# A rewritten table of stage times: another order inside the passes and other counts of one-column matmuls between them

## The chip, the cores and the metric

One Trainium2 chip; the program runs on all eight cores, each on its own share of the batch (no traffic between cores). The metric is the device time in microseconds (us) of the slowest core. The engines are called PE (TensorE matmul), PEld (its weight loads), DVE (VectorE), ACT (ScalarE), POOL (GpSimd) and SP (SyncE, which only issues transfers here).

## The reference

The input x is (4, 256, 128). A cross-attention block of 16 heads comes first, then a transformer of six layers whose attention is local (windows of 32 tokens, each sees itself and the window before it), both added to x through a tanh gate.

```python
x = x + tanh(g_xattn) * cross_attention(layernorm(x), ctx, ctx, mask)
h = layernorm(x)
for i in range(6):                                        # DEPTH
    h = attn_layer(shift_tokens(h), Wqkv[i], qs[i], ks[i], Wo[i]) + h
    h = ffn_layer(shift_tokens(h), ln_g[i], ln_b[i], W1[i], b1[i], W2[i], b2[i]) + h
x = x + tanh(g_ffn) * h
# attn_layer: qkv = x @ Wqkv; q, k = l2norm(.) * scale, turned by cos/sin tables; 16 heads of 64
#             softmax(8 * q k^T over 64 keys) v, then @ Wo
# ffn_layer:  layernorm, (a, gate) = xn @ W1 + b1, then (a * gelu(gate)) @ W2 + b2
# shift_tokens: the second half of the channels comes from the token before
```

## The kernel before

Each core holds half of one sequence plus a carry, 256 tokens in eight slots of 32 tokens. The first 46 us are the cross attention, which the change does not touch. What follows is the stack of six layers, cut into 13 **passes**. A pass (layer, group) works on a group of slots: (0,0), (0,1), (0,2), then (1,1), (1,2), (2,1) and so on to (5,2); group 1 is MIDDLE, group 2 is LAST. A pass (l,1) needs the result of (l-1,1) only, and (l,2) needs (l-1,2) and the keys of (l,1), so two chains of passes run interleaved on the same engines.

Each pass is a chain of **stages**, each a small function for one engine:

- PE: `fill` (QKV projection of a slot, L733), `turn_qk` (transposes, L750), `scores` (L766, L774), `values` (L801), `out_project` (L823), `centre` and `variance` (L840, L847), `gate` and `up` (L859), `down` (L877).
- ACT: `take` and `take_values` (copy what fill made, L995 and L1005), `square` (L1015), `inverse_norms` (a Ln and an Exp, L1021 and L1024), `copy_qkT` (L1034), `exponents` (an Exp for each half of the scores, L1041), `copy_attT` (L1047), `square_x1` (L1065), `deviation` (a Ln and an Exp, L1054 and L1056), `gelus` (three chunks, L1072), and two stages that only load a function table: `load_gelu` (L1059) and `load_exp` (L1076, the table that has both Ln and Exp).
- DVE: `square_sums` (L1247), `sines` (L1259), `unit` (L1268), `shift` (maximum and subtraction of the scores, L1278 and L1280), `sums` (L1289, L1291), `weigh` (L1297), `turn_probs` (L1303), `add_x1` (L1318), `normalise` (L1327, L1331), `inner` (L1340), `new_x` (L1347, which lets the next layer's `fill` start).
- POOL: `cosines` (L562), `rotate` (L571), `tables` (L541).

Nothing is scheduled at run time. `STARTS` gives each pass a start and `WHEN[stage]` gives each part of a stage a time after it. `ORDER` sorts the parts of one stage by that sum, and `run` emits on each engine all its stages, sorted by the same sum. The numbers are no waits: they only fix the order in which each engine's in-order queue is written. Who waits for whom is done with semaphores, whose counts follow from `PLACE`, so each order computes the same.

Two things follow from that. A function table that an ACTIVATE needs and that is not the one last loaded in the queue's order is loaded by an ACT_TABLE_LOAD which the build puts in by itself, straight ahead of that ACTIVATE. It bears no wait; the wait stands on the ACTIVATE behind it. In the program before, the stages `load_gelu` and `load_exp` stand where every Ln, Exp and Gelu finds its table, so no such load is put in among the passes. Second, at the end of `down`, `SPACERS[at]` one-column matmuls of zeros go to PE (L881), whose result nobody reads.

```python
ORDER = {name: sorted(((STARTS[at] + WHEN[name][SEQUENCE.index(at)][part], at, part) ...)) for name in WHEN}
turns = sorted((when, list(WHEN).index(name), name, at, part) for name in stages for when, at, part in ORDER[name])
for _, _, name, at, part in turns:
    stages[name](at, part)
```

SP loads each layer's weights ahead; w_qkv is double buffered, and w_o, w_1 and w_2 wait for the last use in the layer before.

Of the kernel before, what the change touches and what calls it, by code (L numbers as in the profile page):

```python
# [125 lines left out]
STARTS = {(0, 0): 0, (0, 1): 3.66, (0, 2): 12.209, (1, 1): 39.553, (1, 2): 65.511, (2, 1): 85.949, (2, 2): 106.208,  # L126
          (3, 1): 124.597, (3, 2): 142.286, (4, 1): 159.975, (4, 2): 178.849, (5, 1): 197.359, (5, 2): 212.353}
WHEN = {
    "fill": [[0, 0.9, 2.54], [0, 1.2, 2.89, 5.65, 8.149], [0, 0.9, 2.566, 11.001, 13.811],
# [10 lines left out]
    "square": [[2.87, 3.51], [1.8, 3.53, 4.82], [5.976, 6.616, 7.256], [5.83, 6.47, 7.11, 10.794, 12.091],  # L140
               [1.8, 3.09, 5.315], [2.65, 3.29, 6.397, 7.739], [2.65, 3.29, 6.606], [2.65, 3.29, 4.707],
               [2.65, 3.29, 4.707], [2.65, 3.29, 4.707], [2.65, 3.29, 6.606], [1.8, 3.09, 6.485], [1.8, 3.09, 5.66]],
    "sines": [[1.8, 2.92], [2.15, 4.91, 7.23], [1.826, 9.363, 13.071], [2.68, 8.054, 8.744, 10.814, 12.194],
              [2.775, 7.01, 8.39], [2.967, 3.657, 6.397, 7.777], [3.176, 3.866, 6.606], [2.167, 3.816, 6.826],
              [2.167, 3.816, 6.826], [2.167, 3.816, 4.707], [3.176, 3.866, 6.606], [3.055, 3.745, 6.485],
              [1.8, 3.18, 5.709]],
    "cosines": [[1.8, 4.51], [3.56, 6.27, 8.98], [3.141, 5.851, 7.131], [1.8, 4.737, 6.017, 11.374, 12.654],
                [1.8, 4.805, 6.085], [1.8, 3.08, 6.94, 8.22], [1.8, 3.08, 6.94], [1.8, 3.08, 5.65],
                [1.8, 3.08, 5.65], [1.8, 4.51, 5.79], [1.8, 3.08, 6.94], [1.8, 3.09, 6.95], [1.8, 3.09, 5.66]],
    "rotate": [[3.22, 5.93], [4.98, 7.69, 10.4], [4.561, 10.617, 13.811], [3.42, 8.794, 10.084, 13.934, 15.224],  # L150
               [3.515, 7.75, 9.13], [4.36, 5.65, 9.5, 10.79], [4.36, 5.65, 8.36], [4.36, 6.93, 8.22],
               [4.36, 6.93, 8.22], [3.22, 7.07, 8.36], [4.36, 5.65, 8.36], [4.37, 5.66, 8.37], [4.37, 6.94, 8.23]],
# [1310 lines left out]
```

How the kernel before makes its waits and increments, by code:

```python
        def wait(engine, signal, at, part=None):  # L431
            engine.wait_ge(signal.sem, signal.after(at, part))
# [1 line left out]
        def wait_layer(engine, signal, layer):  # L435
            engine.wait_ge(signal.sem, max(signal.after((layer, g)) for g in range(3) if ASKED.get((layer, g))))
# [27 lines left out]
        @block.sync  # L465
# [6 lines left out]
            def load_qkv(layer):  # L472
                if layer >= 2:
                    sp.wait_ge(fill_mm.sem, max(fill_mm.after((layer - 2, g)) for g in range(3) if (layer - 2, g) in FILLED))
                for part in range(3):
                    cols = slice(INNER * part, INNER * part + INNER)
                    sp.dma_start(w_qkv[:, layer % 2, cols], Wqkv[layer][:, cols]).then_inc(w_loaded[part][layer % 2], 16)
# [17 lines left out]
            load_qkv(0)
            load_out(0)
            load_ffn(0)
            load_qkv(1)
            for layer in range(1, DEPTH):
                if layer + 1 < DEPTH:
                    load_qkv(layer + 1)
                load_out(layer)
                load_ffn(layer)
            sp.wait_ge(fin_done, 2)
            sp.dma_start(out[0:P - CARRY, :], x_out[CARRY:P, 0, :]).then_inc(stored, 16)
            sp.wait_ge(fin_done, 4)
            sp.dma_start(out[P - CARRY:STORED, :], x_out[:, 1, :]).then_inc(stored, 16)
            sp.wait_ge(stored, 32)
# [1 line left out]
        @block.gpsimd  # L511
# [16 lines left out]
                                        ALU.mult, ALU.add).then_inc(xq_rest, 1)  # L528
            pool.wait_ge(low_mask_done, 1)
            for m in range(GROUPS):
```

## Time and profile before

| | before |
|---|---|
| median of 3 runs (slowest core) | 303.24 us (302.42 to 305.84) |
| the profiled execution | 302.33 us |
| its span on the slowest core, core 6 | 300.6 us |
| spans of the other cores | 292.5 to 298.5 us |
| busy, share of the span: PE, DVE, ACT, POOL | 81%, 68%, 61%, 45% |
| TensorE clock granted on core 6, mean | 0.881 of full |

How to read it: no engine is full. PE's share is counted with half-clock stretches, and the chain of waits hops between PE, DVE, POOL and ACT. In a kernel like this a row's idle time and its releaser (in square brackets in a timeline row) say how late an instruction could be started without anyone noticing.

### The profile page before, as it was taken

The numbers are of one execution on the slowest core, as the hardware profiler recorded it, in microseconds if no ns is written. First come the engines' busy times: TensorE is split into PE (matmuls) and PEld (weight loads), VectorE is DVE, ScalarE is ACT, GpSimd is POOL, SyncE is SP. The second block draws the span as 40 slices with busy tenths as digits, with TensorE's granted clock in tenths as the row PEclk, the third lists the DMA queues.
The fourth block names the chain that finished last, engine by engine and source line by source line (L and its number), as shares of the span: only waits on it lengthen the run. The fifth ranks groups of instructions, "written<-read, shape, count | busy, mean of one in ns | idle before, by whom it ended". The sixth has DMA issues, their size and how long they took to land.

```text
span 300.6 us, 11251 instructions; the slowest of 8 cores (292.5 to 300.6 us)
## 1 busy us (share of the span) xinstructions
PE 242.7 (81%) x4876; PEld 152.5 (51%) x4880; DVE 205.8 (68%) x416; ACT 182.2 (61%) x352; POOL 135.3 (45%) x114
## 2 busy tenths in 40 slices
PE   5868977978896986788869797795987988868895
PEld 1635431446863563544646555464454664526763
DVE  1497538986668759587696785953758868587524
ACT  2455536784485686576765766764567675793264
POOL 4330576997017705908439181490451808190000
PEclk9575599998597899997999989996699999995799
DMA  5995000002400211024220502215022000400000
GB/s 141 343 323 187 2 1 2 1 5 88 126 2 4 70 17 63 2 53 161 74 75 9 207 2 74 77 8 206 0 75 76 2 4 2 133 17 2 4 2 13
DMA packets 14096, 19.95 MB, mean 66 GB/s; under 512 B 1696, under 2 KB 10464, under 8 KB 13920
## 3 DMA queue, kind: packets, MB, share of 16 engines
q1 hardware_dynamic: 13760, 19.07, 20.3%
q8 instruction: 39, 0.64, 0.9%
q10 hardware_dynamic: 288, 0.17, 0.2%
q14 instruction: 9, 0.07, 0.1%
HBM read 19.14 MB, written 0.10 MB: 64 GB/s over the span
## 4 chain that ended last, share of the span: by engine, by line
PE 44%; issue 18%; DVE 14%; POOL 13%; ACT 10%; DMA 2%; DVEq 0%; POOLq 0%; ACTq 0%
PE ps L733 9%; POOL by_cos L562 6%; PE ps L823 5%; PE ps L859 5%; PE ps L801 5%; PE ps L750 4%; POOL by_sin L571 4%; PE ps L774 3%; DVE xmax L1143 3%; ACT qkT L1034 2%; PE ps L667 2%; ACT L1076 2%; DMA in_a<-pack_a 2%; PE ps L877 2%; PE ps L766 1%
## 5 line engine op out<-in xcount | busy, mean ns | idle before, releaser
L562 POOL TENSOR_TENSOR by_cos<-raw,rot_cos 128x512 f32<-128x512 f32 x41 | 52.2, 1282 | 105.0 <-ACT raw L995 104.9
L733 PE MATMUL ps<-w_qkv,xs 128*32 128x512 f32 (+1 forms) x656 | 69.6, 540 | 12.7 <-DVE xs L1347 6.8
L571 POOL TENSOR_TENSOR by_sin<-by_sin,by_cos 128x512 f32<-128x512 f32 x41 | 52.0, 1282 | 5.3 <-DVE by_sin L1259 3.5
L995 ACT COPY raw<-ps 128x512 f32<-128x512 f32 x41 | 23.9, 584 | 24.1 <-PE ps L733 24.0
L733 PEld LDWEIGHTS ps<-w_qkv,xs 128*32 128x32 f32 x656 | 18.1, 114 | 38.4 <-issue 22.6
L1259 DVE TENSOR_TENSOR by_sin<-ps,rot_sin 128x512 f32<-128x512 f32 x41 | 27.5, 681 | 10.8 <-ACT raw L995 10.2
L1034 ACT COPY qkT<-ps 128x512 f32<-128x512 f32 x41 | 23.3, 586 | 17.2 <-PE ps L750 17.1
L1268 DVE SCALAR_TENSOR_TENSOR by_sin<-ps,by_sin 128x512 f32<-128x512 f32 x41 | 26.8, 686 | 7.0 <-ACT ps L1024 4.5
L750 PE MATMUL ps<-in_a,by_sin 128*128 128x128 f32 x164 | 26.4, 298 | 6.0 <-DVE by_sin L1268 4.5
L801 PEld LDWEIGHTS ps<-raw,v_row 32*64 32x64 f32 x1664 | 20.7, 150 | 18.5 <-DVE raw L1303 16.6
L801 PE MATMUL ps<-raw,v_row 32*64 32x64 f32 (+1 forms) x1664 | 22.4, 250 | 9.0 <-DVE raw L1303 7.7
L1247 DVE TENSOR_REDUCE ps<-squares 128x8 f32<-128x512 f32 x41 | 26.7, 683 | 0.5 <-ACT squares L1015 0.5
L823 PEld LDWEIGHTS ps<-by_cos,w_o 128*64 128x64 f32 x416 | 20.4, 149 | 11.6 <-issue 11.4
L750 PEld LDWEIGHTS ps<-in_a,by_sin 128*128 128x128 f32 x164 | 19.0, 150 | 14.2 <-DVE by_sin L1268 11.9
L823 PE MATMUL ps<-by_cos,w_o 128*64 128x96 f32 (+2 forms) x416 | 23.3, 266 | 2.9 <-ACT by_cos L1047 2.0
L1015 ACT ACTIVATE squares<-raw 128x512 f32<-128x512 f32 x41 | 24.7, 630 | 0.7
L859 PE MATMUL ps<-ffn_in,w 128*128 128x96 f32 (+2 forms) x156 | 21.6, 292 | 1.0 <-DVE ffn_in L1331 0.9
L859 PEld LDWEIGHTS ps<-ffn_in,w 128*128 128x128 f32 x156 | 19.2, 198 | 4.9 <-DVE ffn_in L1331 3.3
L1278 DVE TENSOR_REDUCE row_max<-ps 128x6 f32<-128x384 f32 (+2 forms) x26 | 14.3, 551 | 8.1 <-PE ps L774 8.0
L541 POOL TENSOR_TENSOR rot_cos<-in_c 128x768 f32<-128x768 f32 (+2 forms) x6 | 12.3, 2051 | 16.5 <-DVE q_grp L1159 16.4
L1327 DVE TENSOR_TENSOR normed<-ps,rstd 128x96 f32<-128x96 f32 (+2 forms) x13 | 3.4, 258 | 23.6 <-ACT rstd L1056 23.5
L774 PE MATMUL ps<-qkT 64*32 64x64 f32 x1248 | 16.4, 232 | 3.4 <-issue 3.4
(125 smaller groups left out, 385.2 us busy)
## 6 DMA issues: line engine op xcount, KB each, us to landing
w_qkv<-Wqkv SPq DMA_DIRECT2D x18, 512.0 KB, 6.3
w_o<-Wo SPq DMA_DIRECT2D x6, 512.0 KB, 3.9
in_c<-pack_c SPq DMA_DIRECT2D x1, 2048.0 KB, 14.6
w<-W SPq DMA_DIRECT2D x6, 341.0 KB, 3.1
w<-W SPq DMA_DIRECT2D x6, 192.0 KB, 4.0
in_w<-pack_w SPq DMA_DIRECT2D x1, 384.0 KB, 8.2
in_a<-pack_a SPq DMA_DIRECT2D x1, 320.0 KB, 5.0
in_w<-pack_w SPq DMA_DIRECT2D x1, 256.0 KB, 7.3
```

Source lines behind the costliest of these rows:

```text
L562: nc.gpsimd.tensor_tensor(by_cos[:, slot].rearrange("p (k h d) -> p k h d", k=2, d=HDIM), raw[:, slot].rearrange("p (k h d) -> p k h d", k ...
L571: nc.gpsimd.tensor_tensor(by_sin[:, slot], by_sin[:, slot], by_cos[:, slot], ALU.add).then_inc(rot_done.sem, 1)
L733: mm = nc.tensor.matmul(ps[WIN * q:WIN * q + WIN, FILL[n % 2], width * i:width * i + width], xs[:, WIN * slot:WIN * slot + WIN], weights[: ...
L750: mm = nc.tensor.transpose(ps[:, turn_bank(at, part), P * b:P * b + P], by_sin[:, slot, P * b:P * b + P], ident)
L774: mm = nc.tensor.matmul(ps[cols, banks[odd], lo:lo + 2 * WIN], qkT[rows, slot + 1, pair, cols], qkT[rows, slot:slot + 2, 2 + pair, cols], ...
L801: mm = nc.tensor.matmul(ps[HDIM * odd:HDIM * odd + HDIM, banks[q], col:col + n_cols], v_row[rows, slot + 1, d:d + HDIM], turned[rows, odd, ...
L823: mm = nc.tensor.matmul(ps[c:c + HALF, ATT[SET[at]][0], T_Y:T_Y + n], w_o[:, a, c:c + HALF], attT(at)[:, n * a:n * a + n], start=(a == 0), ...
L859: mm = nc.tensor.matmul(ps[0:fs, ATT[SET[at]][up], P * j:P * j + n], w_1[:, f:f + fs], ffn_in[:, SET[at], 0:n], start=True, stop=True)
L1034: nc.scalar.copy(qkT[:, slot + 1], ps[:, turn_bank(at, part), :].rearrange("p (b i) -> p b i", b=4))\
L1247: nc.vector.tensor_reduce(ps[:, ATT[SET[at]][1], col:col + 8], squares[:, n % SQUARES].rearrange("p (h d) -> p h d", d=HDIM), AX.X, ALU.ad ...
L1259: nc.vector.tensor_tensor(in_halves(by_sin[:, slot]), src[:, :, :, ::-1], table.to_broadcast([P, 2, PER_Q, 2, HDIM // 2]), ALU.mult).then_ ...
L1268: nc.vector.scalar_tensor_tensor(by_head, head_rows(ps[:, ATT[SET[at]][1], col:col + 8], HDIM), 1e12, by_head, ALU.min, ALU.mult).then_inc ...
```

## The change

Every number of `STARTS` and `WHEN` is another one, most by less than 2 us, and `SPACERS` differs. The stages, their sizes and their semaphores are the same. Of the tables one line each:

```diff
-SPACERS = dict(zip(SEQUENCE, [0, 0, 0, 0, 27, 12, 23, 27, 6, 30, 0, 0, 0]))
+SPACERS = dict(zip(SEQUENCE, [0, 0, 0, 0, 18, 6, 5, 21, 44, 34, 16, 0, 0]))
...
-    "load_exp": [[29.461], [37.643], [50.437], [43.289], [38.098], [36.049], [33.479], [32.779], [33.965], [34.665],
-                 [37.234], [42.159], [31.545]],
+    "load_exp": [[28.899], [40.29], [56.355], [43.473], [41.35], [38.107], [39.212], [33.824], [31.811], [37.459], [39.168], [39.812],
+                 [33.477]],
...
-                    nc.tensor.matmul(ps[0:1, ATT[SET[at]][1], 0:1], still[:, 0:1], still[:, 0:1], start=True, stop=True)
+                    nc.tensor.matmul(ps[0:1, ATT[SET[at]][0], 0:1], still[:, 0:1], still[:, 0:1], start=True, stop=True)
```

What the new numbers do to the order, engine by engine: on POOL five pairs of neighbours change places; on PE some fifteen stages move by one or two places; on DVE some twenty do; on ACT some fifty do, and among them are the stages `load_gelu` and `load_exp`. Where these no longer stand between the right neighbours, the build puts in loads of its own: the built program has 29 ACT_TABLE_LOAD before and 55 with the change. The code after the tables stands two lines higher, so L1039 of the change is L1041 of before.

Three places are shown, each as the built program has it.

**ACT, passes (0,1) and (0,2).** `log_var` and `rstd` are the deviation of (0,1), `gelu` its gelus, `raw<-ps` a take of (1,1), `raw<-raw` the exponents of (0,2). Before:

```order
L1054 ACTIVATE log_var<-ps,eps 128x96
L1056 ACTIVATE rstd<-log_var 128x96
L1059 ACT_TABLE_LOAD
L1072 ACTIVATE gelu<-ps,lcol 128x96 x2
L1072 ACTIVATE gelu<-ps,lcol 85x96
L995 COPY raw<-ps 128x512
L1076 ACT_TABLE_LOAD
L1041 ACTIVATE raw<-raw 128x384 x2
```

and with the change:

```order
L1052 ACT_TABLE_LOAD
L1052 ACTIVATE log_var<-ps,eps 128x96
L1054 ACT_TABLE_LOAD
L1054 ACTIVATE rstd<-log_var 128x96
L1057 ACT_TABLE_LOAD
L1070 ACTIVATE gelu<-ps,lcol 128x96 x2
L1039 ACT_TABLE_LOAD
L1039 ACTIVATE raw<-raw 128x384
L1070 ACT_TABLE_LOAD
L1070 ACTIVATE gelu<-ps,lcol 85x96
L993 COPY raw<-ps 128x512
L1039 ACT_TABLE_LOAD
```

The second half of the exponents stands behind the last row. One half of the exponents has moved between the second and the third gelu, so two loads became six. The load_exp of (0,0) has moved in the same way, ahead of the third gelu of (0,0).

**ACT, passes (3,2), (4,1) and (4,2).** `log_norm` and `ps<-log_norm` are the inverse norms of (4,2), `v_row` its values, `qkT` its copies; `centred` and `log_var` belong to (4,1). Before:

```order
L1021 ACTIVATE log_norm<-ps 128x24
L1024 ACTIVATE ps<-log_norm 128x24
L1005 COPY v_row<-ps 128x512
L1005 COPY v_row<-ps 128x256
L1065 ACTIVATE centred<-ps 128x96
L1034 COPY qkT<-ps 128x512 x3
L1054 ACTIVATE log_var<-ps,eps 128x96
```

and with the change:

```order
L1019 ACT_TABLE_LOAD
L1019 ACTIVATE log_norm<-ps 128x24
L1022 ACT_TABLE_LOAD
L1022 ACTIVATE ps<-log_norm 128x24
L1003 COPY v_row<-ps 128x512
L1057 ACT_TABLE_LOAD
L1003 COPY v_row<-ps 128x256
L1032 COPY qkT<-ps 128x512 x2
L1063 ACTIVATE centred<-ps 128x96
L1032 COPY qkT<-ps 128x512
L1052 ACT_TABLE_LOAD
L1052 ACTIVATE log_var<-ps,eps 128x96
```

The load_gelu of (4,1) has moved ahead of the copies, five loads stand where none stood (one more comes ahead of `rstd`, behind the last row shown, where the gelus' load also follows), and `centred` has moved behind two of the copies.

**DVE, passes (4,1) and (4,2).** `gelu` rows are the inner of (4,1), `xs` its new_x, `row_max` and `raw<-ps` the shift of (4,2), `row_sum` its sums. Before:

```order
L1340 SCALAR_TENSOR_TENSOR gelu<-ps,lcol,gelu 85x96
L1278 TENSOR_REDUCE row_max<-ps 128x6
L1280 TENSOR_TENSOR raw<-ps,row_max 128x384
L1347 SCALAR_TENSOR_TENSOR xs<-ps,lcol,xs 64x96 x2
L1289 TENSOR_REDUCE row_sum<-raw 128x12
L1291 RECIPROCAL ps<-row_sum 128x12
```

and with the change:

```order
L1276 TENSOR_REDUCE row_max<-ps 128x6
L1278 TENSOR_TENSOR raw<-ps,row_max 128x384
L1338 SCALAR_TENSOR_TENSOR gelu<-ps,lcol,gelu 128x96 x2
L1338 SCALAR_TENSOR_TENSOR gelu<-ps,lcol,gelu 85x96
L1287 TENSOR_REDUCE row_sum<-raw 128x12
L1289 RECIPROCAL ps<-row_sum 128x12
L1345 SCALAR_TENSOR_TENSOR xs<-ps,lcol,xs 64x96 x2
```

The new_x of (4,1) has moved behind the sums of (4,2).

## Rows read from the trace of the kernel before

**Rows 1.** The page's head, and its chain that ended last by engine.

```profile
span 300.6 us, 11251 instructions; the slowest of 8 cores (292.5 to 300.6 us)
...
PE 44%; issue 18%; DVE 14%; POOL 13%; ACT 10%; DMA 2%; DVEq 0%; POOLq 0%; ACTq 0%
```

**Rows 2.** The load stage at L1059 by line: duration ns min/median/max, first and last start.

```profile
L1059 ACT ACT_TABLE_LOAD  x13: 1283/1283/1283, 71.6 to 293.2; - x13
```

**Rows 3.** Timeline 69 to 73 us: start, us, engine, line, [idle before <-releaser].

```profile
69.57 0.95 DVE L1297 TENSOR_TENSOR raw<-raw,ps 128x768 f32<-128x768 f32 x1
70.44 0.68 DVE L1259 TENSOR_TENSOR by_sin<-ps,rot_sin 128x512 f32<-128x512 f32 x1
...
72.59 2.46 PE L859 MATMUL ps<-ffn_in,w 128*128 128x64 f32 x12 [0.72 <-DVE ffn_in L1331]
```

**Rows 4.** Timeline 75 to 81 us, passes (0,0) to (0,2).

```profile
75.08 0.71 ACT L1072 ACTIVATE gelu<-ps,lcol 128x64 f32<-128x64 f32 x3 [1.83 <-PE ps L859]
...
76.09 1.87 DVE L1247 TENSOR_REDUCE ps<-squares 128x8 f32<-128x512 f32 x3
...
78.22 0.19 ACT L1024 ACTIVATE ps<-log_norm 128x24 f32<-128x24 f32 x1
...
80.87 1.97 PE L750 MATMUL ps<-in_a,by_sin 128*128 128x128 f32 x8
```

**Rows 5.** Timeline of ACT, 84 to 91 us, deviation (0,1) to exponents (0,2).

```profile
84.51 0.34 ACT L1054 ACTIVATE log_var<-ps,eps 128x96 f32<-128x96 f32 x1 [0.30 <-PE ps L847]
...
86.84 0.79 ACT L1072 ACTIVATE gelu<-ps,lcol 128x96 f32<-128x96 f32 x3 [0.37 <-PE ps L859]
...
88.47 1.28 ACT L1076 ACT_TABLE_LOAD   x1
89.76 0.94 ACT L1041 ACTIVATE raw<-raw 128x384 f32<-128x384 f32 x2
```

**Rows 6.** Timeline of ACT: exponents of (1,1), and first take of (3,1).

```profile
112.58 1.26 ACT L1041 ACTIVATE raw<-raw 128x512 f32<-128x512 f32 x2
...
173.02 0.59 ACT L995 COPY raw<-ps 128x512 f32<-128x512 f32 x1 [1.45 <-PE ps L733]
```

**Rows 7.** Timeline of ACT, 226 to 245 us, passes (3,2) to (4,2).

```profile
226.87 0.80 ACT L1072 ACTIVATE gelu<-ps,lcol 128x96 f32<-128x96 f32 x3 [0.61 <-PE ps L859]
...
237.84 0.19 ACT L1021 ACTIVATE log_norm<-ps 128x24 f32<-128x24 f32 x1 [0.76 <-DVE ps L1247]
...
239.81 1.19 ACT L1034 COPY qkT<-ps 128x512 f32<-128x512 f32 x2 [0.40 <-PE ps L750]
...
241.68 0.35 ACT L1054 ACTIVATE log_var<-ps,eps 128x96 f32<-128x96 f32 x1
```

**Rows 8.** Timeline, 246 to 249 us, new_x of (4,1) and sums of (4,2).

```profile
246.61 0.66 DVE L1347 SCALAR_TENSOR_TENSOR xs<-ps,lcol,xs 64x96 f32<-64x96 f32 x2
...
247.33 0.95 DVE L1289 TENSOR_REDUCE row_sum<-raw 128x12 f32<-128x768 f32 x1
...
248.32 0.24 DVE L1291 RECIPROCAL ps<-row_sum 128x12 f32<-128x12 f32 x1
```

**Rows 9.** Timeline of ACT, the last two passes.

```profile
290.24 0.79 ACT L1072 ACTIVATE gelu<-ps,lcol 128x96 f32<-128x96 f32 x3 [1.72 <-PE ps L859]
...
294.81 0.79 ACT L1072 ACTIVATE gelu<-ps,lcol 128x96 f32<-128x96 f32 x3 [0.37 <-PE ps L859]
```

**Rows 10.** Timeline of PE: a stall, the gate and up behind it, and a later gate and up.

```profile
205.83 0.43 PE L774 MATMUL ps<-qkT 64*32 64x64 f32 x5 [2.85 <-issue]
206.19 2.66 PE L859 MATMUL ps<-ffn_in,w 128*128 128x96 f32 x12
...
243.37 1.46 PE L859 MATMUL ps<-ffn_in,w 128*128 128x96 f32 x12
```

**Rows 11.** One window: busy and count of PE, PEld, DVE, ACT, POOL, then PE's clock, DMA share, GB/s.

```profile
208.00:224.00 16.00, 14.44 (x260) 8.15 (x259) 11.61 (x22) 9.47 (x20) 7.51 (x6) 0.75 0.11 33
```

**Rows 12.** The chain that ended last, in order of time: one-column matmuls after down of (3,1).

```profile
210.58 0.74 PE ps L881 x27
```

More of the change, by code:

```diff
@@ L140 @@
[L140 to L152, printed above, removed]
@@ new lines @@
+    "exponents": [[13.51, 14.587], [19.309, 20.69], [27.754, 30.289], [22.757, 25.389], [18.358, 18.463], [21.588, 22.172], [15.368,
+                  16.683], [16.128, 17.726], [16.72, 17.31], [16.333, 17.239], [14.914, 17.484], [23.371, 25.458],
+                  [14.629, 16.356]],
+    "sums": [[16.632], [17.744], [31.475], [26.506], [21.919], [20.094], [18.663], [17.876], [17.053], [19.174], [17.73],
+             [24.528], [17.508]],
+    "weigh": [[17.367], [19.214], [31.877], [26.507], [22.042], [20.174], [19.551], [18.34], [17.547], [20.078], [19.948],
+              [26.505], [17.872]],
@@ new lines @@
+    "out_project": [[21.623], [26.004], [38.766], [34.573], [28.702], [26.507], [26.938], [26.257], [25.771], [23.367], [24.088],
+                    [32.735], [22.783]],
+    "add_x1": [[23.332], [32.996], [41.909], [37.133], [29.908], [29.261], [26.737], [26.717], [29.068], [25.869], [26.14],
+               [36.382], [26.652]],
+    "centre": [[25.026], [30.021], [40.701], [38.055], [29.397], [27.452], [28.496], [26.43], [28.482], [28.8], [26.682], [34.779],
+               [26.343]],
+    "square_x1": [[24.403], [32.861], [42.169], [37.655], [29.579], [28.407], [27.494], [28.042], [28.719], [29.682], [25.066],
+                  [35.53], [28.993]],
@@ new lines @@
+    "deviation": [[24.631], [34.856], [48.044], [40.443], [34.325], [34.089], [32.202], [28.958], [31.511], [31.396], [28.886],
+                  [37.097], [29.352]],
+    "normalise": [[27.231], [34.42], [45.288], [39.969], [33.279], [35.288], [30.206], [29.031], [30.533], [29.099], [29.834],
+                  [37.701], [29.33]],
+    "variance": [[25.523], [32.891], [45.888], [38.571], [31.781], [32.416], [29.673], [28.666], [30.764], [29.743], [26.986],
+                 [36.946], [27.541]],
@@ new lines @@
+    "load_gelu": [[26.612], [34.982], [51.507], [40.676], [34.431], [34.631], [32.352], [29.327], [35.033], [26.503], [29.044],
+                  [39.438], [32.215]],
+    "gate": [[27.534], [34.609], [48.734], [41.328], [35.328], [34.928], [30.683], [31.503], [32.756], [30.425], [31.203],
+             [39.694], [28.096]],
+    "up": [[27.959], [37.404], [49.115], [41.494], [35.753], [36.942], [32.657], [33.903], [33.265], [33.632], [31.27],
+           [41.457], [31.664]],
+    "gelus": [[27.387, 28.639, 29.362], [35.851, 35.962, 36.994], [49.447, 49.777, 50.107], [41.446, 41.589, 42.869], [35.084,
+              36.231, 37.31], [34.675, 35.339, 35.413], [33.722, 33.91, 34.436], [30.444, 30.585, 31.379], [32.761,
+              33.602, 33.725], [31.59, 31.779, 32.267], [29.787, 30.006, 30.408], [41.884, 42.865, 44.101], [29.539,
+              29.95, 30.589]],
@@ new lines @@
+    "inner": [[28.997, 29.137, 30.947], [37.713, 37.759, 38.263], [50.247, 50.557, 50.867], [42.732, 43.778, 43.8], [37.189,
+              37.592, 38.032], [35.981, 36.323, 36.504], [33.739, 34.574, 35.204], [31.919, 32.229, 32.561], [31.477,
+              33.087, 33.162], [34.641, 35.049, 35.165], [32.082, 32.153, 34.164], [42.008, 43.12, 43.988], [29.998,
+              30.52, 32.657]],
+    "down": [[36.372], [38.2], [49.603], [43.824], [38.095], [37.712], [33.852], [35.12], [35.356], [35.445], [32.058], [42.822],
+             [38.207]],
```

133 lines of the change are left out of this document (58 added, 75 removed), and 17 rows, old and new, of the table WHEN.

## Prediction

> **What bounds the kernel now.** I read the page's head and its chain first [rows 1]: the chain that ended last is 44% PE, 14% DVE, 13% POOL and 10% ACT, and it changes engine every microsecond or two. So no engine's busy time sets the time; what does is the path through the stages, and each step has to be judged by the idle time in front of the rows behind it. Next the lines that only load a table: the load_gelu of the 13 passes take 1283 ns each without exception [rows 2], and the 13 load_exp one the same [rows 5], 26 loads in all. Then the timeline of ACT from 70 us on with its releasers, since ACT is the engine whose queue changes most. The reader is to see two things there. ACT mostly waits for PE, with idle times of 0.3 to 0.6 us ahead of a gelu or a Ln [rows 5, 7]: that much delay is free, no more. And between the gelus of one pass and the exponents of the next ACT does not wait at all: gelu, load, exponents stand end to end, and the sums on DVE begin when the exponents end [rows 5, 7, 8]. Whatever is put in there is on the path.
>
> **What the change is worth, part by part.** The jittered times move many stages by a place or two. Most of that costs nothing: a take ahead of a square, or a value copy behind a table load, swaps work of 0.6 us on an engine that is waiting. What costs is that the load stages have lost their places. The built program has 26 more loads, at 1.283 us each 33.4 us more on ACT. A load that the build puts in bears no wait, so it starts as soon as ACT is free and hides in ACT's idle time, if there is any. I take them place by place, with "+" for how much later the stage named is than before.
>
> *(a) Passes (0,0) to (0,2), before: 69 to 91 us.* On DVE, weigh (0.95) and a sines (0.68) now stand ahead of add_x1 of (0,0) [rows 3]: +1.6 on everything up to gate. Gate now stands ahead of up, half of 2.46 us [rows 3], which gives 1.2 back to the gelus: they start at 75.5. Behind the second gelu (0.24 each, a third of [rows 4]) come two loads, so the third ends at 78.8. Its inner and three square_sums (1.87) follow on DVE: 81.1. Ln, an exposed load and Exp, 0.2 + 1.28 + 0.2, end at 82.8, where before the Exp began at 78.2 and ended at 78.4 [rows 4]. One unit takes 0.7, so turn_qk of (0,2) starts near 83.8, before at 80.9 [rows 4]: +2.9. That the Exp is 4.4 late and the transposes 2.9 is because PE was busy with out_project until 80.9. Deviation of (0,1): the load ahead of Ln hides in 0.30 of idle [rows 5] and costs 1.0, the load ahead of Exp is bare, 1.3. From the start of the gelus to the end of the exponents it was 90.7 - 86.8 = 3.9 us [rows 5]; now it is two gelus 0.5, load, half the exponents 0.5, load, gelu 0.3, take 0.6, load, half 0.5, that is 6.2: +2.3. Sum of (a): 2.9 + 1.0 + 1.3 + 2.3 = **7.5 us**.
>
> *(b) Passes (0,2) and (1,1), at 112 us.* Load_gelu stands between the two exponents of (1,1) and brings a second load with it: 2.57 us where ACT did not wait [rows 6]. I take **2.4**, as takes and copies behind it had a little idle time.
>
> *(c) (2,1), (2,2), (3,1).* The exponents keep one load ahead of them. The stray load_exp falls into 1.45 us of idle ahead of a take [rows 6] at one place, and delays the third take under cover of POOL at the other. A value copy between two exponents costs 0.3. Together **0.4**.
>
> *(d) (3,2) and (4,1), at 227 us.* After the deviation of (3,2) stands load_exp, and the gelus bring their own: one load more against 0.61 of idle, 0.7. Then load_gelu again splits the exponents, two loads, 2.6 [rows 7]. Together **3.2**.
>
> *(e) (4,1) and (4,2), at 238 us.* Load ahead of Ln against 0.76 of idle: 0.5. Load ahead of Exp: 1.3. Load_gelu of (4,1) ahead of the copies, against 0.40 of idle and the square_x1 that moved away: 0.6 to 0.7. Then Ln of the deviation, which stood directly behind the last copy, has a load ahead of it and another behind, 2.6 [rows 7]. Queued behind all that is normalise, gate and the gelus of (4,1), and the exponents of (4,2) behind those. Together **5.0**.
>
> *(f) new_x of (4,1).* It now waits behind the sums of (4,2), 0.95 + 0.24, which wait for the exponents; it used to end at 247.3 and will end 1.2 + 0.7 behind the exponents' end at 247.3 [rows 8]: fill of (5,1) is +1.9, and so is the take, behind which a load and the copy of the attention result of (4,2) stand on ACT. **1.9.**
>
> *(g) The last two passes.* Three loads ahead of the gelus of (5,1) against one load and 1.72 of idle: +0.9. A square_x1 ahead of the third gelu and a load against none add nothing beyond it; the deviation of (5,2) then has a bare load, 1.3 [rows 9]. **2.3**, and nothing comes after that could hide it.
>
> *Gains and small terms.* The transposes and centre stages placed a place earlier on PE give 0.5 back at most. The one-column matmuls are 144 where they were 125; 27 of them take 0.74 us [rows 12], so the 19 more are 0.5 us, and most stand where PE waits for new_x anyway. Whether their result goes to the one bank or the other of a pair is read by nobody. The two together: **-0.4**.
>
> The sum is 7.5 + 2.4 + 0.4 + 3.2 + 5.0 + 1.9 + 2.3 - 0.4 = 22.3 us. The profiled execution took 302.33 us (span 300.6), 0.9 under the median of the runs. So 324.6 in its terms, 325.5 against the median; I say **325 us**.
>
> Two costs have no row of their own. One is the clock. PE once waited 2.85 us inside a scores stage, and gate and up behind it took 2.66 where the same twelve took 1.46 at full clock [rows 10]; the mean granted clock of the 16 us behind it is 0.75 [rows 11]. So a PE wait of 2 to 3 us, of which the change makes four or five, can cost anything from nothing (a wait beside a stretch that is slow anyway) to about 3 us. The other is slack that I have not seen, since each sum above follows one path. I let the two cancel, and keep them as rivals.
>
> A page has another price for a load. The Trainium skill, "ScalarE: Activation LUTs", section "What ACT_TABLE_LOAD costs", says that every switch to another set costs about 2.66 us, the load of 1.28 and a drain of 1.38 behind it. By that each of the 16 or so loads on the path would cost 1.38 more. The trace does not show the drain: behind the load at 88.47, which ends at 89.75, the exponents start at 89.76 [rows 5].
>
> **The rivals.**
>
> *Slack swallows half.* Two chains of passes share the engines, so a delay of one may be hidden while the other holds PE; (a) shows such a place, where 1.5 of 4.4 us vanish. For it: idle of 18% of the chain is put down to nothing that the profile shows [rows 1]. Against it: in (b), (d) and (e) both chains pass through the same ACT queue. If half of (a), (e) and (f) is hidden, 7.2 less: about 317; with more, 313.
>
> *The clock falls as well.* Four or five new waits of PE of over 2 us, at 2 to 3 us each [rows 10, 11], give 8 to 12 more: 333 to 337.
>
> *Each switch costs a drain when it is not planned.* If the loads put in cost twice what the planned ones do, 16 loads at 1.28 us more [rows 2] give 20 more: 345. Nothing in the trace speaks for it.
>
> *The other sign: the loads all hide.* The build's loads bear no wait. If ACT reached each of them before its input was there, they would cost nothing and what is left is the order: gate ahead of up 1.2 and the 0.4 of small terms, about 301. It decides only if less than 1 of the 26 loads is bare; but a load between a Ln and the Exp that reads it cannot hide, and there are five such pairs.
>
> **How the numbers follow.** The delays pass as summed, clock and slack near cancelling (318 to 332): 0.56. Slack swallows a third or more (308 to 318): 0.22. Clock falls besides (332 to 340): 0.14. Dearer loads (over 340): 0.03. All hidden, or the order gains more than I see (under 306): 0.05. The range is 311 to 336, which leaves out half of the last two tails and the far end of the slack case. A change of 1% (3 us) is about what a measurement of this kernel can tell from none. Faster by over 1%: 0.03; within 1%: 0.02; slower by over 1%: 0.95.
>
> **What would show it.** In the profile after: 52 loads among the passes, ACT busy up by 33 us; the exponents of (0,2) ending about 7 us later than before; the gap from the first gelu of (0,1) to the end of those exponents 6 us, not 4; two bare loads between the halves of the exponents of (1,1) and of (4,1); gelus of (4,1) later than those of (3,2) by 5 us more than before; the last gelu 2.3 us later relative to copy_attT of (5,1). The prediction is wrong if the loads after a Ln overlap the ACTIVATE behind, if PE's work between the places is stretched by a lower clock, or if a stage that I called free (a sines, a take) turns up in the chain.

## The result, and the profile after

| | before | after |
|---|---|---|
| median (slowest core) | 302.83 us (301.09 to 305.84, 4 runs) | 326.77 us (325.94 to 327.06, 4 runs) |
| the profiled execution | 302.33 us | 327.01 us |
| its span on the slowest core | 300.6 us | 325.2 us (core 1) |

The ratio is 1.0786, 95% interval 1.0742 to 1.083: slower by 7.9%, 23.9 us. The prediction said 325 us in a range of 311 to 336. Here and in all that follows the ratio and its interval come from undisturbed runs alone, a median and its spread are of all runs, and the profiled executions of e6, e8 and e10 are disturbed ones, in which cores show a lower granted clock.

The page's head, its rows of busy time, the row of the clock (tenths of full speed in 40 slices) and the chain, of the kernel after:

```profile
span 325.2 us, 11319 instructions; the slowest of 8 cores (319.8 to 325.2 us)
...
PE 251.9 (77%) x4899; PEld 154.8 (48%) x4899; DVE 205.3 (63%) x416; ACT 215.4 (66%) x378; POOL 135.1 (42%) x114
...
PEclk9675598995796799589999999997995966995999
...
PE 27%; issue 23%; ACT 19%; DVE 14%; POOL 13%; DMA 2%; DVEq 0%; POOLq 0%; ACTq 0%
```

ACT's share of the chain went from 10% [rows 1] to 19%, PE's from 44% to 27%. DVE and POOL have the busy time that they had. ACT has 26 instructions and 33.2 us more (182.2 us, 352 instructions before). All 26 are loads. The lines of ACT that load a table, of the kernel after (line, count, busy us, mean ns, idle before):

```profile
L1057 ACT ACT_TABLE_LOAD x13 | 16.7, 1283 | 0.2
L1074 ACT ACT_TABLE_LOAD x13 | 16.7, 1283 | 0.2
L1039 ACT ACT_TABLE_LOAD x9 | 11.5, 1283 | 0.1
L1070 ACT ACT_TABLE_LOAD x7 | 9.0, 1283 | 0.1
L1052 ACT ACT_TABLE_LOAD x3 | 3.8, 1283 | 0.1
L1054 ACT ACT_TABLE_LOAD x3 | 3.8, 1283 | 0.1
L1019 ACT ACT_TABLE_LOAD x2 | 2.6, 1283 | 0.0
L1022 ACT ACT_TABLE_LOAD x2 | 2.6, 1283 | 0.0
```

That is 52 among the passes. L1057 and L1074 are the two load stages [rows 2]; the other 26 were put in by the build ahead of an Exp, a Gelu or a Ln.

Where the time went is best read from one mark per pass. Below is the start of the gelus of each pass as the gap from the pass before it (a mark is the median of eight cores, and a gap is the difference of two marks), from the timelines of ACT:

| gelus of | before | after | more | in the prediction |
|---|---|---|---|---|
| (0,0), from the start | 75.8 | 76.7 | +0.9 | (a) |
| (0,1) | 11.1 | 16.9 | +5.8 | (a) |
| (0,2) | 23.2 | 26.5 | +3.3 | (a): 7.5 for the three |
| (1,1) | 18.7 | 23.0 | +4.2 | (b): 2.4 |
| (1,2), (2,1), (2,2), (3,1), (3,2) | 93.5 | 91.7 | -1.8 | (c) 0.4, small terms -0.4 |
| (4,1) | 17.4 | 27.1 | +9.7 | (d) and (e): 8.2 |
| (4,2) | 15.1 | 17.5 | +2.5 | (f): 1.9 |
| (5,1) | 29.9 | 30.7 | +0.9 | (g) |
| (5,2) | 4.6 | 5.8 | +1.3 | (g): 2.3 for both |
| to the end of the span | 5.7 | 5.7 | 0 | |

The sum is +26.7 us for the median core. The span of the slowest core grew by less, 24.6 us, since before it stood 5.7 us above the median core and after it 3.5 us.

The timeline of ACT after, in three stretches that answer to [rows 5], [rows 6] and [rows 7, 9] (start, us, engine, line, operation, idle before):

```profile
89.66 1.28 ACT L1052 ACT_TABLE_LOAD   x1
90.95 0.34 ACT L1052 ACTIVATE log_var<-ps,eps 128x96 f32<-128x96 f32 x1
91.31 1.28 ACT L1054 ACT_TABLE_LOAD   x1
92.60 0.28 ACT L1054 ACTIVATE rstd<-log_var 128x96 f32<-128x96 f32 x1
92.90 1.28 ACT L1057 ACT_TABLE_LOAD   x1
94.56 0.57 ACT L1070 ACTIVATE gelu<-ps,lcol 128x96 f32<-128x96 f32 x2 [0.37 <-PE ps L857]
95.15 1.28 ACT L1039 ACT_TABLE_LOAD   x1
96.44 0.52 ACT L1039 ACTIVATE raw<-raw 128x384 f32<-128x384 f32 x1
96.98 1.28 ACT L1070 ACT_TABLE_LOAD   x1
98.28 0.34 ACT L1070 ACTIVATE gelu<-ps,lcol 85x96 f32<-85x96 f32 x1
98.52 0.57 ACT L993 COPY raw<-ps 128x512 f32<-128x512 f32 x1
99.11 1.28 ACT L1039 ACT_TABLE_LOAD   x1
100.40 0.53 ACT L1039 ACTIVATE raw<-raw 128x384 f32<-128x384 f32 x1
...
123.56 0.63 ACT L1039 ACTIVATE raw<-raw 128x512 f32<-128x512 f32 x1
124.21 1.28 ACT L1057 ACT_TABLE_LOAD   x1
125.50 1.28 ACT L1039 ACT_TABLE_LOAD   x1
126.79 0.63 ACT L1039 ACTIVATE raw<-raw 128x512 f32<-128x512 f32 x1
...
259.00 1.28 ACT L1052 ACT_TABLE_LOAD   x1
...
260.65 1.28 ACT L1054 ACT_TABLE_LOAD   x1
...
262.24 1.28 ACT L1070 ACT_TABLE_LOAD   x1
264.33 0.79 ACT L1070 ACTIVATE gelu<-ps,lcol 128x96 f32<-128x96 f32 x3 [0.80 <-PE ps L857]
```

The reader is to see that the predicted places are bare. From the gelus of (0,1) at 94.56 to the end of the exponents at 100.93 it is 6.4 us (before 3.9, predicted 6.2), and between the exponents of (1,1) ACT does nothing but load from 124.21 to 126.78.

What the prediction kept out of its sum, the clock, shows in the timeline of PE after, where the fill behind those loads begins:

```profile
124.83 1.06 PE L731 MATMUL ps<-w_qkv,xs 128*32 128x512 f32 x8 [0.99 <-DVE xs L1345]
127.78 1.06 PE L731 MATMUL ps<-w_qkv,xs 128*32 128x512 f32 x8 [1.88 <-issue]
130.92 1.94 PE L731 MATMUL ps<-w_qkv,xs 128*32 128x512 f32 x8 [2.08 <-issue]
```

and in the windows after (busy and count of PE, PEld, DVE, ACT, POOL, then PE's clock, DMA share, GB/s):

```profile
110.00:122.00 12.00, 10.31 (x230) 7.40 (x227) 6.96 (x14) 8.00 (x18) 4.02 (x4) 1.00 0.17 45
122.00:145.00 23.00, 16.39 (x354) 10.72 (x354) 13.92 (x27) 15.61 (x25) 11.12 (x8) 0.78 0.09 26
145.00:165.00 20.00, 17.12 (x390) 10.18 (x388) 15.13 (x30) 14.06 (x29) 9.94 (x8) 1.00 0.32 108
```

The same eight matmuls of a fill take 1.06 us at full clock (2.4 GHz) and 1.94 us, about as at half of it (1.2 GHz), behind two waits of about 2 us. The stretch behind the loads has a mean granted clock of 0.78 between two of 1.00.

### The profile page after: what moved, and what is told of

Read it like the earlier page. It is cut to its first block, busy times and chain, and to the rows that moved or that the text cites. A ratio compares the mean times of both kernels' runs of the same rounds, so it can differ in the third digit from the quotient of the medians.

```text
span 325.2 us, 11319 instructions; the slowest of 8 cores (319.8 to 325.2 us)
## 1 busy us (share of the span) xinstructions
PE 251.9 (77%) x4899; PEld 154.8 (48%) x4899; DVE 205.3 (63%) x416; ACT 215.4 (66%) x378; POOL 135.1 (42%) x114
## 4 chain that ended last, share of the span: by engine, by line
PE 27%; issue 23%; ACT 19%; DVE 14%; POOL 13%; DMA 2%; DVEq 0%; POOLq 0%; ACTq 0%
PE ps L731 8%; POOL by_cos L560 5%; POOL by_sin L569 4%; PE ps L748 3%; DVE xmax L1141 3%; PE ps L799 2%; PE ps L857 2%; ACT L1039 2%; PE ps L665 2%; DMA in_a<-pack_a 2%; PE ps L772 2%; ACT raw L1039 2%; POOL rot_cos L539 2%; POOL rot_sin L539 2%; ACT L1070 2%
## 5 line engine op out<-in xcount | busy, mean ns | idle before, releaser
L731 PE MATMUL ps<-w_qkv,xs 128*32 128x512 f32 (+1 forms) x656 | 75.2, 569 | 19.9 <-issue 10.7
L748 PE MATMUL ps<-in_a,by_sin 128*128 128x128 f32 x164 | 26.5, 296 | 8.6 <-DVE by_sin L1266 6.7
L1266 DVE SCALAR_TENSOR_TENSOR by_sin<-ps,by_sin 128x512 f32<-128x512 f32 x41 | 26.7, 686 | 7.4 <-ACT ps L1022 5.0
L799 PEld LDWEIGHTS ps<-raw,v_row 32*64 32x64 f32 x1664 | 21.8, 159 | 18.7 <-DVE raw L1301 15.5
L799 PE MATMUL ps<-raw,v_row 32*64 32x64 f32 (+1 forms) x1664 | 23.4, 261 | 6.4 <-DVE raw L1301 5.4
L821 PEld LDWEIGHTS ps<-by_cos,w_o 128*64 128x64 f32 x416 | 22.0, 158 | 12.1 <-issue 12.1
L821 PE MATMUL ps<-by_cos,w_o 128*64 128x96 f32 (+2 forms) x416 | 24.6, 278 | 3.3 <-ACT by_cos L1045 2.9
L748 PEld LDWEIGHTS ps<-in_a,by_sin 128*128 128x128 f32 x164 | 18.7, 148 | 17.6 <-DVE by_sin L1266 15.2
L1338 DVE SCALAR_TENSOR_TENSOR gelu<-ps,lcol,gelu 128x96 f32<-128x96 f32 (+5 forms) x39 | 10.2, 311 | 12.4 <-PE ps L857 6.2
```

Of the source, the lines that this page charges most:

```text
L731: mm = nc.tensor.matmul(ps[WIN * q:WIN * q + WIN, FILL[n % 2], width * i:width * i + width], xs[:, WIN * slot:WIN * slot + WIN], weights[: ...
L748: mm = nc.tensor.transpose(ps[:, turn_bank(at, part), P * b:P * b + P], by_sin[:, slot, P * b:P * b + P], ident)
L799: mm = nc.tensor.matmul(ps[HDIM * odd:HDIM * odd + HDIM, banks[q], col:col + n_cols], v_row[rows, slot + 1, d:d + HDIM], turned[rows, odd, ...
L821: mm = nc.tensor.matmul(ps[c:c + HALF, ATT[SET[at]][0], T_Y:T_Y + n], w_o[:, a, c:c + HALF], attT(at)[:, n * a:n * a + n], start=(a == 0), ...
L1266: nc.vector.scalar_tensor_tensor(by_head, head_rows(ps[:, ATT[SET[at]][1], col:col + 8], HDIM), 1e12, by_head, ALU.min, ALU.mult).then_inc ...
```

## The experiments

The theory is the prediction's: ACT's surplus loads cost the time, each where ACT does not wait. The first rival is that it is the order of the work itself, on ACT or another engine. Each kernel that mixes the two versions has both tables of times, and a list of the stages that take theirs from the other one:

```diff
+def time_of(name, at, part):
+    if (name, at, part) in MOVED:
+        return MOVED[name, at, part]
+    starts, when = (OTHER_STARTS, OTHER_WHEN) if name in OTHERS else (STARTS, WHEN)
+    return starts[at] + when[name][SEQUENCE.index(at)][part]
-ORDER = {name: sorted(((STARTS[at] + WHEN[name][SEQUENCE.index(at)][part], at, part) ...)) for name in WHEN}
+ORDER = {name: sorted((time_of(name, at, part), at, part) ...) for name in WHEN}
```

**e1, the change with the queue of ACT as before.**

```diff
+OTHERS = ['deviate_second', 'take', 'take_values', 'square', 'inverse_norms', 'copy_qkT', 'exponents',
+          'copy_attT', 'deviation', 'square_x1', 'load_gelu', 'gelus', 'load_exp']   # times of before
```

> The changed kernel with ACT's queue in the order of before: 29 table loads instead of 55; PE, DVE, POOL and the one-column matmuls stay as changed. Theory (the loads and ACT's order make nearly all of it): what is left is new_x of (4,1) behind the sums, +1.9, and gate ahead of up against add_x1 two places later, +0.4, less 0.4 of small gains, so 304 to 306 us. Rival (the other engines' order and the clock that PE's waits cost carry a good half on their own): 313 us or more.

Measured 304.71 us (303.29 to 305.31), ratio 1.0143 (1.0085 to 1.0202). Its ACT has 29 loads in all, as before. By the ratios five sixths of the loss go with ACT's queue.

**e2, the kernel before with the queue of ACT of the change.** The same list, the other way round.

> The kernel before with ACT's queue alone in the order of the change: 55 table loads; all other engines as before. Theory: 24 us less the 2 to 3 us of the other engines, so 322 to 325 us. Rival (the other engines' order carries half): 313 us or less.

Measured 331.94 us (330.19 to 333.13), ratio 1.1053 (1.0982 to 1.1123). So ACT's queue alone makes all of the loss and more: its interval lies above that of the whole change, 1.0742 to 1.083. The other parts of the change must give something back here, although e1 says that they cost 1.4% where ACT's queue is in order. That was not expected, and the second group below looks for it.

**e3, the changed order everywhere, but no load more than needed.** The load stages emit nothing, and each Ln, Exp and Gelu asks for its table:

```diff
+            def need(table):
+                if in_place[0] != table:
+                    in_place[0] = table
+                    if table == "gelu":
+                        nc.scalar.preload_act_table(ACT.Gelu)
+                    else:
+                        nc.scalar.preload_act_table_set("natural_log_exp_and_others")
```

> The changed kernel with every stage in its changed order, but the two load stages emit nothing; instead a stage that needs a table emits one load of its own if the other one is in place, and Ln and Exp share one table. 30 loads instead of 55. It tells the loads apart from the order of the other ACT stages. Theory (the surplus loads are the cost): the split exponents of (0,2) still need two loads between, +2.6, and the 2 us of the other engines remain, so 307 to 310 us. Rival (stages that moved on ACT, such as square_x1 behind the copies, cost as much as the loads): 315 us or more.

Measured 308.14 us (306.2 to 308.34), ratio 1.0243 (1.0169 to 1.0317), with 30 loads. The 25 surplus loads of the change cost 18.6 us by the times (326.8 - 308.1) and 16.4 by the ratios, 0.65 to 0.75 us each for 1.28 us of ACT: a little under half of their time did not reach the end. What is left of ACT's new order is 3.4 us (308.1 - 304.7), and the gap of (0,2) is 1.6 of it (24.3 in e1, 25.9 in e3), where the split exponents need two loads more even so.

**e4, the change with DVE's queue as before.**

```diff
+OTHERS = ['add_second', 'norm_second', 'start_second', 'square_sums', 'sines', 'unit', 'shift', 'sums',
+          'weigh', 'turn_probs', 'add_x1', 'normalise', 'inner', 'new_x']   # times of before
```

> The changed kernel with DVE's queue in the order of before: add_x1 of (0,0) and new_x of (4,1) stand at their old places. Theory (my terms: 1.6 for add_x1 and 1.9 for new_x): 3.5 us less than the changed kernel, 323 us. Rival (both are covered by ACT's delays): 326 to 327 us, no change.

Measured 326.81 us (325.77 to 329.44), ratio 1.0899 (1.0818 to 1.0981): nothing gained, where 3.5 us were expected. By the marks, the gelus of (0,2) start 1.0 us earlier than in the change and those of (1,2) 0.8 later; the gap of (4,2) is 1.1 shorter and that of (5,1) 1.1 longer. So more than half of each DVE term (1.6 and 1.9) shows where it was read, and it is lost again in the passes behind.

The second group takes the other parts out one by one in the kernel before, and tests the size of (b).

**e5, the kernel before with PE's order of stages of the change.**

```diff
+OTHERS = ['turn_second', 'fill', 'turn_qk', 'scores', 'values', 'out_project', 'centre', 'variance',
+          'gate', 'up', 'down']   # times of the change
```

> The kernel before with PE's stages alone in the order of the change; the one-column matmuls, ACT, DVE and POOL as before. In the trace with ACT's queue as before and the other three engines as changed, the passes (2,2) to (3,2) were 3 us shorter than before and the others 7 us longer. Theory A (the gain is PE's, the losses are DVE's): 299 us against 302. Theory B (the losses are PE's too, a transpose or a fill that waits ahead of another chain's work): 303 to 306 us.

Measured 307.64 us (306.71 to 310.48), ratio 1.02 (1.012 to 1.0279). PE's new order is a loss of 4.7 us by itself (3.6 to 8.4 by the interval). It comes in small pieces: the gaps of (0,1), (1,2), (1,1), (3,1) and (5,1) are 1.4, 1.7, 0.6, 0.6 and 0.6 us longer.

**e6, the kernel before with the counts and the bank of the one-column matmuls of the change.**

```diff
-SPACERS = dict(zip(SEQUENCE, [0, 0, 0, 0, 27, 12, 23, 27, 6, 30, 0, 0, 0]))
+SPACERS = dict(zip(SEQUENCE, [0, 0, 0, 0, 18, 6, 5, 21, 44, 34, 16, 0, 0]))
-                    nc.tensor.matmul(ps[0:1, ATT[SET[at]][1], 0:1], still[:, 0:1], still[:, 0:1], start=True, stop=True)
+                    nc.tensor.matmul(ps[0:1, ATT[SET[at]][0], 0:1], still[:, 0:1], still[:, 0:1], start=True, stop=True)
```

> The kernel before with the counts of one-column matmuls of the change and the other PSUM bank for their result; every order as before. Theory (they stand where PE waits for new_x): no change, within 0.5 us. Rival (44 of them, 1.2 us, after down of (3,2), and 16 where none were, delay the next fills, or they keep the clock up): 1 us or more, either way.

Measured 298.0 us (294.37 to 299.69), ratio 0.9825 (0.9729 to 0.992): 4.9 us faster than before (2.4 to 8.2 by the interval). The expectation of no effect fell. The part of the change that I took for next to nothing is one that gains. How it divides between the counts and the bank is taken up with e9 and e10.

**e7, the kernel before with DVE's order of the change.** The list of e4, the other way round.

> The kernel before with DVE's stages alone in the order of the change. Where ACT's queue was full of table loads, putting DVE's order back gained nothing. Theory (without those loads the two places are bare): add_x1 of (0,0) two places later costs 1.6 and new_x of (4,1) behind the sums 1.9, so 3 to 4 us slower than before, the gelus of (0,1) and of (4,2) later. Rival (they are covered here too): within 1 us of before.

Measured 307.56 us (306.65 to 308.47), ratio 1.0182 (1.0111 to 1.0254). Without the surplus loads the DVE moves are bare: the gelus of (0,0) start 1.65 us later, where (a) read 1.6 (the cores spread over 3 to 5 us there, so the tenths are luck), and the gap of (4,2) is 1.9 longer, where (f) read 1.9. In the change, by e4, the same moves cost nothing.

**e8, two loads between the exponents of (1,1), nothing else.**

```diff
+                if (at, odd) == ((1, 1), 1):
+                    nc.scalar.preload_act_table(ACT.Gelu)
+                    nc.scalar.preload_act_table_set("natural_log_exp_and_others")
```

> The kernel before with two table loads more, between the two exponents of pass (1,1): 2.57 us on ACT at a single place, all else as before. In the changed kernel the same two loads came with a pass 4.2 us longer. Theory (the delay also makes PE wait for sines, and the clock falls): 3.5 to 4.5 us slower than before, with PE idle before a fill near 117 us and a granted clock below 1 behind it. Rival (the delay goes through as it is, or less): 2.6 us slower or less.

Measured 307.57 us (305.13 to 310.0), ratio 1.0156 (1.0043 to 1.0269): 4.7 us for 2.57 us of loads. The interval is 1.3 to 8.1 us, so the time alone does not exclude the 2.6 us of the rival; the gap of (1,1) does. It is 18.7 us in all eight cores before and 22.2 to 24.4 in e8 (23.7 against 18.7 by the marks), 3.5 us longer at the least, and no other gap moves by more than 0.7. The timeline of ACT of e8, core 0:

```profile
110.90 0.63 ACT L1044 ACTIVATE raw<-raw 128x512 f32<-128x512 f32 x1
111.55 1.28 ACT L1041 ACT_TABLE_LOAD   x1
112.84 1.28 ACT L1042 ACT_TABLE_LOAD   x1
114.13 0.63 ACT L1044 ACTIVATE raw<-raw 128x512 f32<-128x512 f32 x1
```

The fills behind it in PE's timeline of e8, core 0:

```profile
112.17 1.06 PE L733 MATMUL ps<-w_qkv,xs 128*32 128x512 f32 x8 [1.56 <-DVE xs L1350]
115.12 1.93 PE L733 MATMUL ps<-w_qkv,xs 128*32 128x512 f32 x8 [1.89 <-issue]
118.27 1.93 PE L733 MATMUL ps<-w_qkv,xs 128*32 128x512 f32 x8 [1.21 <-issue]
```

The same place in PE's timeline of before, core 0:

```profile
116.82 1.92 PE L733 MATMUL ps<-w_qkv,xs 128*32 128x512 f32 x16 [1.56 <-DVE xs L1347]
120.31 1.06 PE L733 MATMUL ps<-w_qkv,xs 128*32 128x512 f32 x8 [1.57 <-issue]
```

Two windows of e8, core 0:

```profile
109.00:115.00 6.00, 2.67 (x32) 1.09 (x31) 3.20 (x9) 5.94 (x10) 0.00 (x0) 1.00 0.34 92
115.00:121.00 6.00, 4.66 (x73) 1.32 (x80) 5.42 (x7) 3.07 (x7) 3.85 (x4) 0.51 0.00 0
```

Before, 16 matmuls run on in 1.92 us, one wait of 1.57 follows, and the clock is full. With the two loads PE waits 1.89 us in the middle of the fills, works only 2.67 of 6 us, and the next 6 us are granted 0.51: two fills cost 0.87 us more each. All eight cores of e8 have a fill of 1.93 or 1.94 us behind a wait here, and before it is 1.06 or 1.07 in all eight. The cores with the least are 1 and 2, 3.5 us: 2.57 of loads and 0.9 beside a lower clock. The other six have 1.4 to 2.2 us more. In three of them (0, 3 and 6) a wait of 1.3 to 1.6 us stands in the next scores, of the kind that the third group is about, and in the others (4, 5 and 7) the mean granted clock of the gap is 0.72 to 0.78, against 0.85 in cores 1 and 2.

The third group asks what the counts do. Across the eight cores of before, a wait that nothing in the profile explains stands in the values of (5,1), always with 50 of the small matmuls left. Here one core of before, and then the same place of e12 (which has the counts of the change):

```profile
277.85 0.76 PE L801 MATMUL ps<-raw,v_row 32*64 32x32 f32 x50 [1.47 <-issue]
```

```profile
272.45 1.35 PE L914 MATMUL ps<-raw,v_row 32*64 32x32 f32 x69 [0.96 <-issue]
```

It is x50 in all eight cores before (0.83 to 1.47 us), x69 in all eight of e12 (0.41 to 0.96 us) and of e6 (0.37 to 1.43 us), and x50 again in all eight of e5, which has PE's new order but the old counts. The change has 19 one-column matmuls more than before, and 69 - 50 = 19. So the wait sits at a fixed place of PE's instruction stream, not at a fixed piece of the work or a moment, and the counts decide which work it hits. The wait in the scores of [rows 10], those of (3,2), is of the same kind: before, all eight cores wait there 0.65 to 2.85 us with 5 matmuls left, and 0.52 to 1.68 us in the scores of (3,1) with 1 left. In e5 both places are the same ones, and e6, e12 and the kernel after have neither. The passes (2,2) and (3,1), in whose time these two waits fall, take 37.2 us before and 34.5 in e6 and in e12. That is 2.8 us of the 4.9; where the rest comes from is not shown.

**e9, the kernel before with 33 fewer one-column matmuls after (1,2) and (2,1).**

```diff
-SPACERS = dict(zip(SEQUENCE, [0, 0, 0, 0, 27, 12, 23, 27, 6, 30, 0, 0, 0]))
+SPACERS = dict(zip(SEQUENCE, [0, 0, 0, 0, 0, 6, 23, 27, 6, 30, 0, 0, 0]))
```

> The kernel before with its one-column matmuls 0 and 6 after (1,2) and (2,1) instead of 27 and 12, so 33 fewer ahead of the scores of (3,2), as many fewer as with the changed counts; after (2,2), (3,1), (3,2) and (4,1) they stay as before, and so does the bank. In the trace of before PE stands still inside a scores stage, at instruction 6076 and 6869 of its stream, while w_qkv is loaded. Theory (the place of PE's instruction fetch against the weight loads is what the counts change): passes (2,2) and (3,1) together 2 to 3 us shorter, 299 to 300 us. Rival (the counts act where they stand, by delay or by keeping the clock): passes (2,2) to (3,2) as before, 302 to 303 us.

Measured 304.67 us (302.85 to 306.55, 10 runs), ratio 1.0076 (1.0032 to 1.0121). The gap of (3,1) is 1.5 shorter, but that of (2,1) is 4.0 longer, for a wait that before has nowhere. PE's timeline of e9, core 0:

```profile
166.38 0.46 PE L859 MATMUL ps<-ffn_in,w 128*128 128x96 f32 x2
170.88 1.59 PE L859 MATMUL ps<-ffn_in,w 128*128 128x96 f32 x10 [4.04 <-issue]
```

All eight cores have it, 2.67 to 5.15 us long, and always with 10 of the 12 matmuls of that row left. A gain was foretold, and that missed. The fixed place holds here too: with 33 fewer one-column matmuls ahead, the wait in the values of (5,1) has 50 - 33 = 17 left, in all eight cores. Core 0 of e9:

```profile
277.34 0.53 PE L801 MATMUL ps<-raw,v_row 32*64 32x64 f32 x17 [1.70 <-issue]
```

The traces also show what moves while PE waits. The DMA queues of e9, core 0, from 166.8 to 170.8 us, the time of the 4.04 us wait (packets, MB, share of 16 engines):

```profile
q1 hardware_dynamic: 252, 0.91, 57.1%
q8 instruction: 1, 0.02, 1.4%
```

Queue 8 brings a packet of 16 KB, of the kind that the profile calls instruction, 39 times in the span. In all 14 kernels the waits of 0.4 us or more at the three places named above and at the one of e9, 236 in number, end 1.2 to 1.7 us after such a packet has landed. The wait of 1.57 us in the fills of before, which is none of this kind, ends 2.8 to 6.2 us after one. At this place of e9 the packet starts 0.3 to 2.8 us after PE has stopped, beside transfers of queue 1, and PE waits 2.7 to 5.2 us here against 0.4 to 3.5 at the three others. So PE seems to wait there for a block of its instructions; that is read from the times of packets and waits, and no run moved the transfers themselves.

**e10, the kernel before with the other bank only.**

```diff
-                    nc.tensor.matmul(ps[0:1, ATT[SET[at]][1], 0:1], still[:, 0:1], still[:, 0:1], start=True, stop=True)
+                    nc.tensor.matmul(ps[0:1, ATT[SET[at]][0], 0:1], still[:, 0:1], still[:, 0:1], start=True, stop=True)
```

> The kernel before with the result of the one-column matmuls in the other PSUM bank; counts and orders as before. Theory: nobody reads it, no change within 0.5 us (302 to 303 us). Rival (PE and the engine that reads this bank got in each other's way): 1 to 4 us faster, which would take the place of the counts in explaining the 4.9 us that counts and bank gave together.

Measured 303.38 us (298.34 to 316.74, 10 runs), ratio 0.99 (0.9844 to 0.9957): 0.4% to 1.6% faster, 1.3 to 4.7 us, where no change was expected. So a part of what e6 gains, up to all of it by the intervals, may be the bank's, and why it should be worth anything stays open. It is not by the waits in the scores: e10 has both in all eight cores, with 1 and with 5 left as before, so that they go is the work of the counts.

**e11, the change with the counts and the bank of before.** The diff of e6 reversed, applied to the kernel after.

> The changed kernel with the counts and the bank of the one-column matmuls of before; every order as changed, 55 table loads. Theory (the counts save 5 us in either surrounding, which is also why ACT's changed order on the kernel before came out at 331.9): 331 to 332 us. Rival (with ACT late everywhere PE's stalls are covered): 326 to 327 us, no change.

Measured 334.81 us (333.62 to 335.1), ratio 1.1048 (1.1003 to 1.1093): 8.0 us slower than the change (6 to 10 by the two ratios). That settles what e2 left open: with the old counts and bank the whole change stands where e2 stands, 1.1048 against 1.1053, so the new orders of the other engines cost nothing that can be measured beside ACT's queue, and the new counts and bank give 8.0 back. The passes (2,2) and (3,1) have 2.7 us of it (38.2 here, 35.4 in the change), as much as in e6. The interval of e6 and this one overlap, so the two gains need not differ.

**e12, the kernel before with the counts and the bank of the change, and gate of (0,0) ahead of up.**

```diff
+MOVED = {('gate', (0, 0), 0): 26.811}     # up of (0,0) stands at 26.821
```

> The kernel before with the counts and bank of the change, and gate of (0,0) ahead of its up; every other place as before. It is meant to beat both kernels. Theory: the counts give 5 us and gate ahead of up another 1, its half of 2.46 us, 297 us. Rival (the gain at (0,0) is covered, as the attention of (0,1) is the longer way there): 298 us, as with the counts alone.

Measured 297.71 us (295.56 to 298.41), ratio 0.9806 (0.9729 to 0.9884): 1.9% faster than before, and level with e6 within the intervals. The gelus of (0,0) start 1.3 us earlier, as (a) had it (1.2), and the gap of (0,1) is 1.2 longer: the gain does not arrive.

## Why the prediction was right or wrong

**The sign, the cause and the size** held. 325 us stood against 326.77, and by e3 the surplus loads are 16 to 19 of the 24 us. But that the sum came out within 2 us is luck, as errors of both signs met. Two of its terms are also added up wrongly, by 0.1 us each and with opposite signs: (d) is 0.7 + 2.6 = 3.3 and (g) 0.9 + 1.3 = 2.2.

**(a), 7.5 us.** Its loads are bare as read (6.2 against 6.4 us between the gelus of (0,1) and the end of the exponents), but by the marks of the eight cores it is 10.0. It was under-sized, and the clock is the likely reason. The order of PE and DVE is not: e2, which has only ACT's queue from the change, is 9.1 us later at the same mark. The window behind the place, for core 2 of before:

```profile
84.00:102.00 18.00, 14.99 (x354) 8.06 (x356) 14.38 (x29) 12.10 (x23) 10.24 (x9) 0.91 0.01 3
```

and for core 2 of the kernel after:

```profile
94.00:112.00 18.00, 13.79 (x236) 6.51 (x232) 13.26 (x25) 13.82 (x23) 11.28 (x9) 0.72 0.03 5
```

Seven of eight cores have 0.88 or more there before, and seven of eight 0.72 after. No run took the loads of (a) alone, so this is read and not tested.

**(b), 2.4 us.** The place and the loads were right, and the size was not: 4.2 in the change, 5.0 in e8, and 3.5 in the cores with the least of both. The loads stand bare, 2.57 us; they cut the fills in two and the clock falls, which is 0.9 more, and a wait in the scores or a longer stretch of low clock adds the rest in some cores only.

**The clock against the slack.** "I let the two cancel" is the step that failed as a statement, though its sum did little harm. The slack is real (e4: the DVE terms vanish), and so is the clock (e8), but no run weighs the one against the other over the whole kernel, and the largest thing on the gain side was neither. It was the counts and the bank.

**Gains and small terms, -0.4 us.** The step failed. The new counts and the other bank, taken for 0.5 us of PE of which the sum keeps 0.1, are worth -4.9 us alone (e6) and -8.0 in the change (e11). The matmuls moved the wait of [rows 10], which the prediction read only for what the clock costs. The five middle passes, where I expected 0.0, show part of it: -1.8. PE's moved stages, "0.5 back at most", cost 4.7 us alone (e5).

**The DVE terms** of (a), 1.6, and (f), 1.9, were read right: e7 has both. In the changed kernel they add nothing to the end (e4), most likely as ACT is late there anyway. They should not have been summed with the ACT terms of the same stretch. (f) shows in the mark of (4,2), +2.5, and e4 shows that its removal comes back in the next pass.

**(d) and (e), 8.2 us**, measured 9.7; **(g), 2.3 us**, measured 2.2. **(c), 0.4**, is too small to be told from the counts.

**The dearer load.** The Trainium skill, "ScalarE: Activation LUTs", section "What ACT_TABLE_LOAD costs", gives 2.66 us for a switch, 1.38 of it a drain. By that, e8's two loads would cost 5.3 us, and 5.0 were measured, so the total seems to bear it out. The rows do not: the load at 112.84 ends at 114.12 and the Exp behind it starts at 114.13, and in the change the two loads between the exponents of (1,1) are followed at once as well. What is beyond the 2.57 us shows on PE: the slow fills, and in some cores the wait in the scores.

**The rivals.** That the loads all hide fell with e1 and e3. Slack swallowing half, and the clock falling besides, both turned out true in part, but neither carried the time out of the middle case. The dearer load fell with the rows above.

The books, in us beside the kernel before: surplus loads 16 to 19 (after less e3), the rest of ACT's order 3.4 (e3 less e1), the rest of the change 1.4% or 3.5 to 4.3 (e1 less before). In all 23 to 26, against 23.9; these are steps of one path from after to before, so they add up by construction. What they are worth depends on the path: PE's order +4.7 and DVE's +4.7, less 4.9 of counts and bank, each measured alone, make 4.5 for the last step, but beside ACT's surplus loads the orders cost nothing (e11 against e2) and counts and bank give 8.0. The five pairs that changed places on POOL were never taken alone.

What stays open is the proof by a run that the wait at a fixed place of the instruction stream is for the instructions themselves, as the times of the packets suggest: a run with the weights loaded at another time would give it. Open too is what the bank does, and where the gain of counts and bank comes from beyond the 2.7 to 2.8 us of the passes (2,2) and (3,1).
